# Memory folds and token statistics moved out of the setup, and one group of transposes moved to another PSUM bank

**Profile.** How to read it: one execution, slowest core, us unless ns; L and a number is a source line. 1 busy time by engine, 2 the same in 40 slices (tenths; PEclk the granted TensorE clock), 3 DMA queues, 4 the chain that set the end, 5 groups by cost and what they waited for, 6 DMA issues and landing times. The chain is left out here.

```text
span 2167.0 us, 33009 instructions
## 1 busy us (share of the span) xinstructions
PE 1903.7 (88%) x9338; PEld 1526.3 (70%) x9338; DVE 1391.4 (64%) x3745; ACT 1035.5 (48%) x2449; POOL 694.6 (32%) x1056
## 2 busy tenths in 40 slices
PE   5664479999999898999899998999889998999898
PEld 4553367777777776777677776777777776777787
DVE  4799965443899875443799984443599995444211
ACT  2466644442576554442467653444266753444111
POOL 0345423330244323330234432332133441433022
PEclk9888789999999999999999999999999999999999
DMA  3222212101223202110232212110133221110164
GB/s 100 90 73 81 95 38 79 36 29 45 77 86 103 92 22 85 36 36 1 87 104 86 86 62 78 36 36 9 56 101 102 87 79 64 37 36 22 47 218 156
DMA packets 75842, 151.22 MB, mean 70 GB/s; under 512 B 9328, under 2 KB 36720, under 8 KB 75696
## 3 DMA queue, kind: packets, MB, share of 16 engines
q1 hardware_dynamic: 65328, 139.04, 19.6%
q10 hardware_dynamic: 10368, 10.49, 1.5%
HBM read 134.16 MB, written 15.34 MB: 69 GB/s over the span
## 5 line engine op out<-in xcount | busy, mean ns | idle before, releaser
L538 PE MATMUL bank<-tT_hi,wgu 128*128 128x512 f32 x800 | 292.6, 426 | 19.4 <-ACT act_g L556 10.3
L1171 DVE BATCH_NORM_STATS2 bn_True<-r_True 128x6 f32<-128x512 f32 x432 | 269.2, 692 | 3.2 <-ACT r_True L1034 3.2
L836 POOL TENSOR_SCALAR r_True<-R_True,tau_True 128x256 f32<-128x256 f32 x432 | 197.0, 475 | 180.4 <-DVE tau_True L1198 180.4
L1430 POOL TENSOR_SCALAR prob_rest<-prob_rest,rinv_rest 128x128 f32<-128x128 f32 x192 | 136.6, 727 | 314.6 <-DVE rinv_rest L1606 314.6
L521 POOL TENSOR_TENSOR act_g<-act_g,cwB 128x512 f32<-128x512 f32 x88 | 112.0, 1272 | 347.8 <-ACT act_g L556 347.8
L1034 ACT ACTIVATE r_True<-R_True,neg_tau_True 128x256 f32<-128x256 f32 x432 | 179.4, 498 | 89.0 <-DVE tau_True L1198 89.0
L891 PE MATMUL bank<-fold_G,wT_True 128*128 128x256 f32 x768 | 176.1, 382 | 26.2 <-ACT R_True L1023 17.0
L538 PEld LDWEIGHTS bank<-tT_hi,wgu 128*128 128x128 f32 x800 | 154.2, 193 | 60.1 <-DVE hidden L564 12.6
L1023 ACT ACTIVATE R_True<-bank,one_less_max_True 128x256 f32<-128x256 f32 x288 | 111.8, 471 | 164.0 <-DVE one_less_max_True L1151 164.0
L548 PE MATMUL bank<-wd,hidden 128*128 128x256 f32 x800 | 189.1, 380 | 1.2 <-DVE hidden L564 1.2
L891 PEld LDWEIGHTS bank<-fold_G,wT_True 128*128 128x128 f32 x768 | 143.0, 190 | 52.2 <-ACT R_True L1023 22.2
(11 more groups left out here) (254 smaller groups left out, 3948.9 us busy)
## 6 DMA issues: line engine op xcount, KB each, us to landing
wgu<-wgu_split SPq DMA_DIRECT2D x100, 512.0 KB, 3.5
wqkv_rest<-in_wqkv SPq DMA_DIRECT2D x45, 384.0 KB, 3.1
wgu_split<-parts SPq DMA_DIRECT2D x25, 512.0 KB, 2.9
wd<-in_wd SPq DMA_DIRECT2D x100, 128.0 KB, 3.5
cwB<-cw_dram SPq DMA_DIRECT2D x32, 256.0 KB, 4.0
whole<-in_wgu SPq DMA_DIRECT2D x25, 256.0 KB, 3.4
wo_rest<-in_wo ACTq DMA_DIRECT2D x3, 2048.0 KB, 10.8
wqkv_first<-in_wqkv SPq DMA_DIRECT2D x15, 384.0 KB, 3.0
```

The source lines that it names most:

```text
L538: last = pe.matmul(self.ps[bank[which]][:, :], self.wgu[:, n % BUFS, w, which, c, :], t[:, c, :], start=(i == 0), stop=(i == len(terms) - 1))
L836: last = pool.tensor_scalar(r[:, i, j, e, :], R[:, pair[i], j, e, :], BIG, tau[:, i, 2 * j + e:2 * j + e + 1], ALU.min, ALU.max)
L1171: dve.bn_stats(bn[:, k % 2, i, j, :], r[:, i, j, :, :].rearrange("p e n -> p n e")).then_inc(m.stats_done, 1)
L1430: pool.tensor_scalar(prob[:, t, 0:w], prob[:, t, 0:w], rinv[:, t:t + 1], 1.0, ALU.mult, ALU.mult).then_inc(m.prob_ready, 1)
```

**Starting point.**

| what | value |
|---|---|
| time, median of 3 runs (lowest, highest) | 2168.06 us (2167.26, 2170.97) |
| the profiled execution's own time | 2168.89 us |
| its span in the trace | 2167.0 us |
| mean granted TensorE clock | 0.963 of full speed |
| TensorE / VectorE / ScalarE / GpSimd busy, share of the span | 88% / 64% / 48% / 32% |
| setup: statistics of the memory start | 3.95 us |
| setup: statistics of the last four token tiles end | 16.73 us |
| setup: the gains, last of the small loads, have landed by | 10.94 us |
| first memory attention, 120 to 140 us: TensorE / VectorE / ScalarE busy, clock | 11.30 / 18.72 / 11.02 us of 20, 0.88 |
| causal attention, 900 to 1000 us: TensorE / VectorE / ScalarE busy, clock | 97.31 / 43.60 / 46.95 us of 100, 1.00 |
| third group of transposes, all 64 heads: TensorE's weight loads waited for ScalarE's copy | 31.1 us |
| the same, its matmuls | 16.0 us |

**Task.**

```python
# memory attention: 8 heads of 128, 256 memory slots, 3 steps
Q = layernorm(hidden) @ Wq.T
mn = layernorm(memory); K = mn @ Wk.T; V = mn @ Wv.T        # by head
for _ in range(3):
    w = entmax15(einsum('bhsd,hnd->bhsn', xi, K) * beta)
    xi = einsum('bhsn,hnd->bhsd', w, V)
x = x + concat_heads(xi) @ Wo.T
# then, in each sequence: causal softmax attention with 16 heads of 128,
# a router, 16 experts (top 6) and a shared expert, added to x
```

**Modification.**

- Setup takes statistics of the memory alone before it makes keys; the small loads go out on ScalarE's queue, ahead of the first sequence's tokens, whose statistics come between the saves of the folds; the other sequences' tokens are loaded later. All keys and values, and the output weights, are kept in a buffer (`wT_first`) that the first memory attention later fills with its weights.
- Setup makes fold A alone. The first memory attention makes fold G during its first turn and fold O during its second, in banks 4 and 5 (ScalarE saves both); VectorE takes the statistics of the other 12 token tiles near the end of that stage. The loop's memory attention has none of this.
- In all causal attention, the third group of transposes goes to bank 3 in place of bank 6. The scores of the fourth token tile, which use bank 3, now wait for ScalarE's copy of it.

The diff, without tiles, semaphores and repeated calls:

```diff
         @block.sync
         def _(sp):
             sp.dma_start(memory[:, :, :], io["memory"].rearrange("(c p) d -> p c d", p=P)).then_inc(memory_in, 16)
-            for dst, name in ((g_mem, "g_mem"), (b_mem, "b_mem")):
-                sp.dma_start(dst[:, :], io[name].rearrange("(p a) -> p a", a=1)).then_inc(small_in, 16)
-            sp.dma_start(half_beta[:, :], io["log_beta"].rearrange("(a h) -> a h", a=1).to_broadcast([P, MH])).then_inc(small_in, 16)
-            sp.dma_start(stats["gains"][:, :, :], io["gains"]).then_inc(small_in, 16)
-            sp.dma_start(wkT[:, :], io["wkT"]).then_inc(kv_w_in, 16)
-            sp.dma_start(wvT[:, :], io["wvT"]).then_inc(kv_w_in, 16)
+            sp.dma_start(wkT[:, :], io["wkT"]).then_inc(k_w_in, 16)
+            sp.dma_start(wvT[:, :], io["wvT"]).then_inc(v_w_in, 16)
             sp.dma_start(wq[:, :, :], io["wq_m"].rearrange("(h p) d -> p h d", p=P)).then_inc(q_w_in, 16)
-            sp.dma_start(woT[:, :, :], io["woT"].rearrange("(h p) d -> p h d", p=P)).then_inc(o_w_in, 16)
+            sp.dma_start(woT, io["woT"].rearrange("(h p) d -> p h d", p=P)).then_inc(m.o_w_in, 16)
 
...
         @block.scalar
         def _(act):
-            for b in range(B):
+            for dst, name in ((g_mem, "g_mem"), (b_mem, "b_mem")):
+                act.dma_start(dst[:, :], io[name].rearrange("(p a) -> p a", a=1)).then_inc(small_in, 16)
+            act.dma_start(half_beta[:, :], io["log_beta"].rearrange("(a h) -> a h", a=1).to_broadcast([P, MH])).then_inc(small_in, 16)
+            act.dma_start(stats["gains"][:, :, :], io["gains"]).then_inc(small_in, 16)
+
+            def load_tokens(b):
                 act.dma_start(x_all[:, place(b) * TB:(place(b) + 1) * TB, :],
-                              io["hidden"][b].rearrange("(t p) d -> p t d", p=P)).then_inc(tokens_in[b], 16)
+                              io["hidden"][b].rearrange("(t p) d -> p t d", p=P)).then_inc(m.tokens_in[b], 16)
+
+            load_tokens(0)
             act.wait_ge(small_in, 4 * 16)
             act.activation(half_beta[:, :], half_beta[:, :], ACT.Exp).then_inc(beta_ready, 1)
             act.wait_ge(beta_ready, 1)
...
-                if h >= 2:
-                    act.wait_ge(fold_done, h - 1)
-                act.activation(kT[:, h % 2, :], ps[h % 2][:, 0:MN], ACT.Copy, scale=half_beta[:, h:h + 1]).then_inc(kT_ready, 1)
-
-            save_k(0)
+                act.activation(kT[:, h, :], ps[h % 2][:, 0:MN], ACT.Copy, scale=half_beta[:, h:h + 1]).then_inc(kT_ready, 1)
+            for b in range(1, B):
+                load_tokens(b)
             keep_inputs(act, m, ps, stats, 0)
...
-            for t in range(NT + NC):
-                dve.bn_aggr(mv[:, t, :], bn[:, t, :]).then_inc(stats_done, 1)
-            dve.wait_ge(stats_done, 2 * (NT + NC))
-
-            dve.tensor_scalar(arg[:, 0:NT], mv[:, 0:NT, 1], 1.0 + LN_EPS, LN_EPS * LN_EPS, ALU.mult, ALU.add).then_inc(root_done, 1)
-            dve.tensor_scalar(arg[:, NT:NT + NC], mv[:, NT:NT + NC, 1], LN_EPS, None, ALU.add).then_inc(root_done, 1)
-            dve.wait_ge(root_done, 2)
-            inverse_root(dve, stats["scale"][:, :], arg[:, :], tmp[0][:, :], tmp[1][:, :], root_done, Tally(before=2))
-            dve.tensor_copy(stats["mean"][:, :], mv[:, 0:NT, 0]).then_inc(root_done, 1)
...
+            inverse_root(dve, root[:, :], arg[:, 0:NC], tmp[0][:, 0:NC], tmp[1][:, 0:NC], memory_step, Tally(before=2 * NC + 1))
+            for c in range(NC):
+                dve.tensor_scalar(memory_n[:, c, :], memory[:, c, :], mv[:, c, 0:1], root[:, c:c + 1],
                                   ALU.subtract, ALU.mult).then_inc(memory_done, 1)
-            dve.wait_ge(root_done, 2 + ROOT_OPS + 1)
-            dve.nop(nofuse=True)
-            normalise_inputs(dve, m, x_all, stats, place(0), 0)
 
             def save_v(h):
                 dve.wait_ge(kT_ready, h + 1)
-                if h >= 2:
-                    dve.wait_ge(fold_done, h - 1)
-                dve.tensor_copy(vT[:, h % 2, :], ps[h % 2][:, MN:2 * MN]).then_inc(vT_ready, 1)
+                dve.tensor_copy(vT[:, h, :], ps[h % 2][:, MN:2 * MN]).then_inc(vT_ready, 1)
+
+            def save_a(h):
+                dve.wait_ge(fold_done, h + 1)
+                dve.tensor_copy(fold["A"][:, h, :, :], ps[2 + h % 2][:, :].rearrange("p (c n) -> p c n", c=DC)).then_inc(a_saved, 1)
 
             save_v(0)
-            for h in range(MH):
+            save_v(1)
+            save_a(0)
+            dve.wait_ge(m.tokens_in[0], 16)
+            lo, at = NC, place(0) * TB
+            for t in range(TB):
+                dve.bn_stats(bn[:, lo + t, :], x_all[:, at + t, :]).then_inc(token_step, 1)
+            save_v(2)
+            save_a(1)
+            dve.wait_ge(token_step, TB)
+            for t in range(TB):
+                dve.bn_aggr(mv[:, lo + t, :], bn[:, lo + t, :]).then_inc(token_step, 1)
+            save_v(3)
+            save_a(2)
+            dve.wait_ge(token_step, 2 * TB)
+            dve.tensor_scalar(arg[:, lo:lo + TB], mv[:, lo:lo + TB, 1], 1.0 + LN_EPS, LN_EPS * LN_EPS, ALU.mult, ALU.add).then_inc(token_step, 1)
+            dve.wait_ge(token_step, 2 * TB + 1)
+            inverse_root(dve, stats["scale"][:, at:at + TB], arg[:, lo:lo + TB], tmp[0][:, lo:lo + TB], tmp[1][:, lo:lo + TB], token_step, Tally(before=2 * TB + 1))
+            dve.tensor_copy(stats["mean"][:, at:at + TB], mv[:, lo:lo + TB, 0]).then_inc(token_step, 1)
+            save_v(4)
+            save_a(3)
+            dve.wait_ge(token_step, 2 * TB + 1 + ROOT_OPS + 1)
+            normalise_inputs(dve, m, x_all, stats, place(0), 0)
+            for h in range(4, MH):
                 if h + 1 < MH:
                     save_v(h + 1)
-                dve.wait_ge(fold_done, h + 1)
-                dve.tensor_copy(fold["A"][:, h, :, :], ps[2 + h % 2][:, :].rearrange("p (c n) -> p c n", c=DC)).then_inc(ap_saved, 1)
-                dve.tensor_copy(fold["O"][:, h, :, :], ps[6 + h % 2][:, :].rearrange("p (c n) -> p c n", c=NC)).then_inc(ap_saved, 1)
+                save_a(h)
 
...
 
-
             keys_values(0)
-            pe.wait_ge(q_w_in, 16)
-            pe.wait_ge(o_w_in, 16)
             for h in range(MH):
                 if h + 1 < MH:
                     keys_values(h + 1)
+                if h == 0:
+                    pe.wait_ge(q_w_in, 16)
                 pe.wait_ge(kT_ready, h + 1)
-                pe.wait_ge(vT_ready, h + 1)
-                if h == 1:
-                    pe.wait_ge(m.hT_ready, TB)
                 if h >= 2:
-                    pe.wait_ge(ap_saved, 2 * (h - 1))
-                    pe.wait_ge(g_saved, h - 1)
-                k, v = kT[:, h % 2, :], vT[:, h % 2, :]
+                    pe.wait_ge(a_saved, h - 1)
                 for c in range(DC):
-                    pe.matmul(ps[2 + h % 2][:, c * MN:(c + 1) * MN], wq[:, h, c * P:(c + 1) * P], k, start=True, stop=True)
-                for c in range(NC):
-                    pe.matmul(ps[4 + h % 2][:, c * MN:(c + 1) * MN], v[:, c * P:(c + 1) * P], k, start=True, stop=True)
-                for c in range(NC):
-                    last = pe.matmul(ps[6 + h % 2][:, c * D:(c + 1) * D], v[:, c * P:(c + 1) * P], woT[:, h, :], start=True, stop=True)
+                    last = pe.matmul(ps[2 + h % 2][:, c * MN:(c + 1) * MN], wq[:, h, c * P:(c + 1) * P], kT[:, h, :], start=True, stop=True)
                 last.then_inc(fold_done, 1)
+            for pair in PAIRS:
+                transpose_inputs(pe, m, ps, ident, 0, pair, (5, 7)[pair[0] // 2])
+
+
+KEYS, VALUES, OUTPUT = 0, 2, 3
+
...
@@ -929,6 +943,26 @@
                 if heads[-1] == MH - 1:
                     last.then_inc(m.out_done, 1)
 
+            def fold_g(heads):
+                for h in heads:
+                    if beside:
+                        break
+                    if h >= 2:
+                        pe.wait_ge(m.fold_saved, h - 1)
+                    for c in range(NC):
+                        last = pe.matmul(ps[4 + h % 2][:, c * MN:(c + 1) * MN], vT[:, h, c * P:(c + 1) * P], kT[:, h, :], start=True, stop=True)
+                    last.then_inc(m.fold_done, 1)
+
+            def fold_o(heads):
+                for h in heads:
+                    if beside:
+                        break
+                    pe.wait_ge(m.o_w_in, 16)
+                    pe.wait_ge(m.fold_saved, MH + h - 1)
+                    for c in range(NC):
+                        last = pe.matmul(ps[4 + h % 2][:, c * D:(c + 1) * D], vT[:, h, c * P:(c + 1) * P], woT[:, h, :], start=True, stop=True)
+                    last.then_inc(m.fold_done, 1)
...
+                        fold_g((0, 1))
                         down(at)
                         scores(other[0], coming, 1)
+                        fold_g((2, 3))
                         up(at + 2)
                         scores(other[1], coming, 0)
+                        fold_g((4, 5))
                         down(at + 1)
...
```

(127 more changed lines are left out.)

4 lines of the change are left out of this document (3 added, 1 removed).

**Estimate beforehand.** Statistics then TensorE were taken to bound setup, VectorE to be busiest in the first memory attention (18.72 of 20 us), TensorE in causal attention (97%). Sum: 2168 - 24 + 2 - 27 = 2119 us, likely range 2108 to 2134.

**Effect.** Run time went down by 2.5%.

The changed kernel takes 2114.44 us (median of 4 runs, 2111.6 to 2116.18) against 2167.66 us before (4 runs, 2166.87 to 2170.97): a ratio of 0.975, with a 95% interval of 0.9733 to 0.9767, or 53.2 us less.

What follows compares the result with a forecast made beforehand.

Steps and rivals of the forecast that it cites:

- Causal attention, forecast at -27 us: Causal attention: third transposes need not wait for ScalarE's copy of bank 6, 0.42 us a head, 27 us over 64 heads.
- No new wait in bank 3: Causal attention: ScalarE's copy out of bank 3 is done before the fourth scores, so no wait is added.
- Setup, forecast at -24 us: Setup: earlier memory and two folds fewer, less 3 us charged, let the scores start 24 us before 55.23.
- 14.0 earlier (forecast 13): Setup: memory normalised without waiting for all tokens' statistics, ready some 13 us earlier.
- two folds less save 13.8: Setup: without folds G and O each of 8 heads takes 1.73 us of TensorE, 13.8 us less.
- 3.7 were given back (forecast 3): Setup: input transposes coming last and first tokens' statistics among VectorE's saves, charged together with 3 us.
- forecast near 8: Setup: memory alone, with the same root, should be normalised near 8 us, in place of 21.01.
- First memory attention, forecast at +2 us: First memory attention: TensorE and ScalarE have room for the moved folds; 2 us charged for late sweeps and transposes.
- The other tokens' statistics, forecast as free: First memory attention: statistics of 12 tiles, about 8 us of VectorE, fall into its output-product waits and cost nothing.

**Why the prediction was right.**

The forecast was 2119 us, in a range of 2108 to 2134; the median is 2114.44. Its causes, judged one by one:

**Main causes: two waits were taken away.** In each head of causal attention TensorE stood idle until ScalarE had copied the first group of transposes out of the PSUM bank that the third group needed; and the setup made the memory wait for statistics of tokens that it doesn't use, and TensorE make two folds before anything else could run. With the bank change alone, in the kernel before, the time fell to 2135.1 us from 2166.04, by 30.9 us; the other 20.7 us, down to 2114.44, are mainly the setup's, less what the first memory attention pays. (2114.44 comes from another series, in which the kernel before took 2167.66 us, so differences between the two series are good to some 2 us.)

**Causal attention, forecast at -27 us.** Right: the four stages lost 28.52 us. The term was 0.42 us a head for 64 heads. In the second sequence the heads of the loop come 10.86 us apart before and 10.39 after, in start-to-start times of their transposes, so a head gains 0.47. That is 28.2 us over the 60 intervals. The trace had listed that wait twice, as 16.0 us of matmuls and 31.1 us of weight loads. Both count idle time of a pipelined engine, and the gain lies near the upper one. TensorE was busy for 97% of the stage at full clock, so what it lost came off the stage in full. That the wait and not the bank cost this time was shown by the changed kernel with the old wait put back: 2151.3 us, 36.9 more, of which 34.5 lie in the four causal stages. Perfetto Trace Analysis of the Trainium skill, in Optimization Strategy, says that one gap that keeps coming back on the engine that should be saturated can mean too little SBUF or PSUM for the next tile; the trace agrees, with a gap of 0.25 us before the same matmul in each head, and a free bank that ended it. PSUM — Partial Sum Buffer of the Trainium skill, in its summary of rules for kernel authors, has TensorE use another bank while PSUM is read; here ScalarE reads bank 6 for 0.60 us while TensorE goes on in bank 3.

**No new wait in bank 3.** Right: ScalarE's copy ended at 806.41 us, and the scores that need the bank started at 807.41.

**Setup, forecast at -24 us.** Right: -24.15. The parts: keys and values start at 9.72 us in place of 23.75, 14.0 earlier (forecast 13); two folds less save 13.8, as a head took 1.73 us of TensorE in place of 3.45; and 3.7 were given back (forecast 3), as VectorE's saves held TensorE up at 22.74 us and the tokens are transposed last. The memory was normalised at 6.76 us in place of 21.01, forecast near 8, and the keys then waited for the small loads. With folds G and O back in the setup the kernel took 2129.33 us, 14.9 more than the changed one; with the other tokens' statistics back ahead of the keys it took 2132.29, 17.9 more. The two setups grew by 14.9 and 17.0 us, together more than 24.15, since neither takes back the late statistics and transposes of the first tokens, and since the second's token statistics ended at 21.96 us, against 16.73 before.

**First memory attention, forecast at +2 us.** Right in size, in part by luck: +2.81 in the trace, of which 1.1 are the moved folds'. VectorE's Newton steps find 24 thresholds in this stage, four to a turn, and their starts date it. The cause was named, late sweeps, and it can be seen. The timeline of ScalarE and VectorE in the changed kernel's first turn:

```profile
74.34 1.09 ACT L1105 ACTIVATE fold_G<-bank 128x512 f32<-128x512 f32 x2
...
75.29 1.72 ACT L1082 ACTIVATE r_False<-R_False,neg_tau_False 128x256 f32<-128x256 f32 x4
76.25 2.52 DVE L1235 BATCH_NORM_STATS2 bn_False<-r_False 128x6 f32<-128x512 f32 x4 [0.47 <-ACT r_False L1082]
```

Two saves of fold G stand before the second half of the sweep, and VectorE, which bounds the stage, waits 0.47 us for that sweep. In the kernel before VectorE had no wait at that place. By the starts of the thresholds the first turn is 0.6 us longer, and the second, with fold O, as much again. The interval in which this falls is 11.4 us in all three traces with the moved folds and 10.8 to 10.9 in all three without them.

The other 1.7 us are not the folds'. Some 1.2 of them came in the fourth turn, which holds none, and that turn was as long (30.8 us over three thresholds, against 30.8 changed and 29.6 before) in the kernel with the bank change alone, whose first memory attention is that of before. In that turn a small operation of VectorE meets a subtraction of GpSimd. The timeline of VectorE and GpSimd in the fourth turn, before and then after:

```profile
194.72 0.17 DVE L1151 TENSOR_SCALAR one_less_max_False<-mx_False 128x4 f32<-128x4 f32 x1
194.78 1.27 POOL L602 TENSOR_TENSOR parts<-whole,parts 128x512 fp32r<-128x512 f32 x1
```

```profile
168.71 0.69 DVE L1209 TENSOR_REDUCE mx_False<-bank 128x2 f32<-128x512 f32 x1 [1.41 <-PE bank L905]
...
171.75 1.28 POOL L611 TENSOR_TENSOR parts<-whole,parts 128x512 fp32r<-128x512 f32 x1
172.46 0.60 DVE L1215 TENSOR_SCALAR one_less_max_False<-mx_False 128x4 f32<-128x4 f32 x1
```

The operation took 0.17 us where it started ahead of the subtraction, and 0.60 where it started behind, ending with it. In all six traces together, the second to fifth turns have 24 intervals that hold such a pair: the four in which the operation took 0.17 us last 8.7 to 8.8 us, and the 20 in which it took 0.58 to 1.23 last 10.0. The kernel before has one of the short ones, the changed kernel none. The operation itself gives 0.4 of the 1.2 us here. The rest goes with the wait of 1.41 us for TensorE's scores: the granted clock was 0.50 from 160 to 168 us, until after the turn's first threshold at 167.13, while before it was 1.00 from 187 us on, ahead of that threshold at 190.16. The last 0.5 us came at the end of the stage.

**The other tokens' statistics, forecast as free.** Right. They fell into VectorE's waits for the output products; 1.12 and 1.17 us of these waits were left, so VectorE was never the one waited for there. VectorE's last three additions of these products stand 10.11 and 9.18 us apart with the statistics between them, and stood 10.12 and 9.17 apart before. The end of the stage, after its last threshold, took 30.95 us against 30.44, but this difference arose ahead of the statistics: VectorE's second addition came 5.85 us after that threshold in place of 5.34, and TensorE's granted clock in the first 5 of these was 0.92 in place of 1.00.

**Not forecast: 5.73 us less in the loop's memory attention**, whose code is the same, and about as much as the median lies below the forecast (4.6). The largest part is 4.2 us in the second one, and 3.0 of these come before its first threshold, 24.1 us after the stage's start before and 21.1 after. Half of the 3.0 is only a shift of the event that cuts the stages: GpSimd's addition came 3.5 us after TensorE's first scores before, and 5.0 after them in the changed kernel. The other half is the clock in these scores, of which the first 32 products took 10.18 us before and 8.75 after. The windows view of the 10 us from their start, before and then after, with the granted clock as the third number from the end:

```profile
1033.69:1043.69 10.00, 10.00 (x32) 8.25 (x33) 4.81 (x19) 1.57 (x4) 0.72 (x1) 0.69 0.56 195
```

```profile
995.27:1005.27 10.00, 10.00 (x40) 8.55 (x41) 5.87 (x23) 2.56 (x6) 0.72 (x1) 0.84 0.58 197
```

TensorE had been idle for 4.92 and 4.54 us ahead of them. Counted from TensorE's first scores, the three stages took 866.1 us before and 862.1 after, so 1.8 of the 5.73 us belong to causal attention. With the old wait put back they took 865.9 us; the three other kernels without the wait took 861.0 to 862.1. So some 4 us go with the wait's removal in these six traces, one of each kernel. Part of it is the clock at the start of the second stage; the rest, and why the clock rose sooner there, are open.

**What to carry to other kernels.**

Where one engine is busy for all of a stage, look for one short idle time that comes back in every turn, and price it by the distance from one start to the next, not by the idle time listed: 0.47 us a head gave 28.5 us over four stages. Before a first product, ask what data each wait ahead of it needs, and let statistics, loads and folds for later stages come later, in a stage that another engine bounds. There they are cheap but not free: 13.8 us of TensorE's work was moved for 1.1 us that can be laid to it, paid in copies that stood before work that the bounding engine needed.

**What the runs showed of the hardware.**

A small load that is issued early need not land early. The gains' load was issued at 2.17 us, ahead of the tokens on its queue, and was still waited for until 8.76 us, beside the weights' loads of the other queue; before, issued at 2.70 us on the weights' queue and ahead of them, beside the four loads of tokens, it was waited for until 10.94.

A small operation of VectorE on 128x4 numbers, which takes 0.17 us, took 0.58 to 1.23 us in the middle of the first memory attention's turns where it started during GpSimd's subtraction of 128x512 numbers, and ended with it. Beside the subtraction VectorE's maxima over 128x512 numbers in PSUM kept their 0.66 to 0.68 us (the one that started at 171.76 us, for example).

The same first scores of the first memory attention ran at a granted clock of 1.00 in the changed kernel and 0.91 with folds G and O back in the setup, 1.7 us apart at the first threshold. TensorE had been idle for 2.41 and 2.51 us ahead of them. In the kernel before, where TensorE made all three folds ahead of the same scores and then was idle for 2.25 us, they ran at 1.00, so the folds alone don't explain the 0.91; its cause is open. The clock of a stage's start can so blur differences of a microsecond or two.
